# A fill of an unused tile and a wait for it, between row gathers

### Which function is being tuned?

```python
x = x + _L0_gnn_ref(_layernorm(x), edge_index, ...)   # 4 heads of 64
x = x + _L0_ffn_ref(_layernorm(x)[None], ...)[0]
x = x + _L1_gnn_ref(_layernorm(x), edge_index, ...)   # 8 heads of 32
x = x + _L1_ffn_ref(_layernorm(x)[None], ...)[0]

# both _gnn_ref, with h = x @ W of shape (nodes, heads, width):
e = leaky_relu(a_src[src] + a_dst[dst])
e = exp(e - segment_max(e, dst)[dst])
alpha = e / segment_sum(e, dst)[dst]
msg = alpha[:, :, None] * h[src]
out = segment_sum(msg, dst)
```

### Which lines change?

Within `again`, which issues the gathers of all chunks but the first two, POOL fills an unused tile of 128x256 float32 with zeros ahead of every second lot, and waits until the fill is complete before it issues the next four gathers. That is 4 fills a chunk, 53 chunks a stage and two stages: 424 fills. Nothing reads the tile.

```diff
-    HELD = 4
-    assert tiles % T == 0 and N % 2 == 1 ...
+    HELD, REST = 4, 2
+    assert LOTS % REST == 0 and tiles % T == 0 and N % 2 == 1 ...
...
+        pad = c.sb("pad", [P, 2 * P])
...
+        paused = c.sem("paused")
...
+                def pause(n):
+                    nc.gpsimd.memset(pad[:, :], 0.0).then_inc(paused, 1)
+                    pool.wait_ge(paused, n)
+
                 def again(i, r):
                     pool.wait_ge(src_in[r], i * 16 + 32)
                     for q in range(LOTS):
                         pool.wait_ge(summed, i * (2 * T) + r * T + (q + 1) * LOT + RING * LOT)
                         pool.sem_inc(passed, 1)
+                        if q % REST == 0:
+                            pause(((2 * i + r) * LOTS + q) // REST + 1)
                         for u in range(LOT):
                             gather(r, q * LOT + u)
```

More of the change, by code:

```diff
@@ L1163, in sum_messages @@
     WC, AC = slice(DIM, DIM + H), slice(DIM, DIM + 2 * H)
-    HELD = 4
-    assert tiles % T == 0 and N % 2 == 1 and H % 4 == 0 and T % BANKS == 0 and LOTS % RING == 0 and LOTS % HELD == 0
+    HELD, REST = 4, 2
+    assert LOTS % REST == 0 and tiles % T == 0 and N % 2 == 1 and H % 4 == 0 and T % BANKS == 0 and LOTS % RING == 0 and LOTS % HELD == 0
     with Ctx(nc, name) as c:
```

### What did one profiled run look like?

One profiled execution on the slowest core, in us unless ns is written; L12 is line 12 of the kernel. 1 busy time (PEld: TensorE's weight loads), 2 busy tenths in 40 slices (PEclk: granted clock), 3 DMA queues, 4 the chain that ended last, 5 costly groups with the idle time before them and its releaser, 6 DMA issues. The chain is left out here.

```text
span 9537.4 us, 84666 instructions
## 1 busy us (share of the span) xinstructions
PE 7052.1 (74%) x22541; PEld 4066.6 (43%) x22541; DVE 6168.5 (65%) x17557; ACT 3421.3 (36%) x7448; POOL 5232.2 (55%) x5326
## 2 busy tenths in 40 slices
PE   0536666666668999999997577767667549999985
PEld 0422222222224555555556233333333346666654
DVE  7967777777776555555545788888888863333335
ACT  0313433433443333333334334444343453333324
POOL 0137777777771110010433777777777576777753
PEclk9768888888889999999998777777777759999998
DMA  3246666666671000000215676666666542222229
GB/s 102 73 136 214 215 216 218 214 214 214 216 219 58 27 27 20 25 27 27 28 23 145 200 219 213 216 217 218 214 217 219 182 132 61 67 71 66 66 70 318
DMA packets 665409, 1341.19 MB, mean 141 GB/s; under 512 B 202523, under 2 KB 401278, under 8 KB 664034
## 3 DMA queue, kind: packets, MB, share of 16 engines
q0 software_dynamic: 238688, 579.40, 23.8%
q1 hardware_dynamic: 399616, 730.71, 22.3%
q10 hardware_dynamic: 26626, 25.65, 0.8%
HBM read 711.27 MB, written 636.81 MB: 141 GB/s over the span
## 5 line engine op out<-in xcount | busy, mean ns | idle before, releaser
L1249 POOL DMA_INDIRECT g_acc<-htab,g1sm_src x1760 | 1755.2, 997 | 545.5 <-issue 492.0
L1249 POOL DMA_INDIRECT g_acc<-htab,g0sm_src x1760 | 1717.6, 976 | 588.1 <-issue 501.8
L1356 PE MATMUL g1sm_sump<-g_acc,g1sm_to 128*128 128x264 f32 x3520 | 1511.8, 535 | 410.5 <-DVE g_acc L1502 328.0
L1356 PE MATMUL g0sm_sump<-g_acc,g0sm_to 128*128 128x260 f32 x3520 | 1316.1, 467 | 384.6 <-DVE g_acc L1502 292.9
L1502 DVE TENSOR_TENSOR g_acc<-g_acc 128x256 f32<-128x256 f32 x3520 | 1462.0, 416 | 98.1 <-ACT g_acc L1287 30.1
L802 POOL DMA_INDIRECT re_rerows<-rtab,re_resrc x1024 | 986.8, 964 | 375.8 <-issue 294.7
L1356 PEld LDWEIGHTS g1sm_sump<-g_acc,g1sm_to 128*128 128x128 f32 x3520 | 663.4, 235 | 1215.9 <-DVE g_acc L1502 840.5
L1356 PEld LDWEIGHTS g0sm_sump<-g_acc,g0sm_to 128*128 128x128 f32 x3520 | 576.4, 205 | 1091.9 <-DVE g_acc L1502 742.4
L2383 DVE SCALAR_TENSOR_TENSOR g_acc<-f_yp,f_wgt,g_acc 128x256 f32<-128x256 f32 x784 | 342.6, 479 | 953.2 <-PE f_yp L2303 949.0
L2171 POOL DMA_DIRECT2D x<-g_acc x25 | 20.0, 799 | 1548.3 <-DVEq L2392 1396.9
L1525 DVE SCALAR_TENSOR_TENSOR g_acc<-g_acc,g1sm_side,g1sm_sump 128x264 f32<-128x264 f32 x1705 | 817.9, 480 | 0.2
(11 more groups left out here) (453 smaller groups left out, 9372.8 us busy)
## 6 DMA issues: line engine op xcount, KB each, us to landing
sums<-g_acc SPq DMA_DIRECT2D x440, 528.0 KB, 3.7
sums<-g_acc SPq DMA_DIRECT2D x440, 520.0 KB, 3.7
z<-k_arena SPq DMA_DIRECT2D x96, 512.0 KB
k_arena<-z SPq DMA_DIRECT2D x33, 1024.0 KB, 14.2
g_acc<-htab,g0sm_src POOLq DMA_INDIRECT x1760
g_acc<-htab,g1sm_src POOLq DMA_INDIRECT x1760
x<-g_acc POOLq DMA_DIRECT2D x48, 512.0 KB, 3.4
re_rerows<-rtab,re_resrc POOLq DMA_INDIRECT x1024
```

The source lines that it names most:

```text
L1249: nc.gpsimd.indirect_dma_start(slot[a][:, u, :], None, table, bass.IndirectOffsetOnAxis(ap=src[a][:, u:u + 1], axis=0)).then_inc(landed[a] ...
L1356: nc.tensor.matmul(sump[u % BANKS][:, 0:W], to[u // LOT % RING][:, u % LOT, :], slot[a][:, u, 0:W], start=True, stop=True).then_inc(summed, 1)
```

### What were the times without the change?

| what | value |
|---|---|
| median of 3 runs | 9536.18 us (9533.15 to 9544.1) |
| the profiled execution | 9539.16 us |
| its span in the profile | 9537.4 us |
| busy: PE, DVE, ACT, POOL | 7052.1, 6168.5, 3421.3, 5232.2 us |
| gathers of the first message stage, first to last start | 607.4 to 2859.9 us |
| gathers of the second message stage, first to last start | 5225.0 to 7515.1 us |
| granted TensorE clock, mean of the span | 0.867 |

### What happened to the run time?

Change in run time: +1.2%.

The changed kernel takes 9652.33 us in the median (9646.81 to 9656.32, 6 runs) against 9536.16 us (9533.15 to 9544.1, 6 runs) for the kernel before. The ratio is 1.012 with a 95% interval of 1.0107 to 1.0133: slower by 116.2 us, or 0.274 us for each of the 424 fills. The profiled execution has a span of 9648.6 us, 111.2 us longer than before.

What follows compares the result with a forecast made beforehand. The prediction took the message stages to be bound by GpSimd's issue of gathers, with nothing removed and 424 fills added at 0.42 us each, 178 us in all, for 9714 us, range 9640 to 9800.

Steps and rivals of the forecast that it cites:

- the stages are bound by GpSimd's issue: Both message stages: other engines are ahead of GpSimd, which starts a gather per 1.28 and 1.29 us, so added work moves the end.
- the next gather starts 0.29 us after a fill it waited for: Behind each fill: a GpSimd instruction that waited for GpSimd's own work started 7.3/25 = 0.29 us after it.
- a fill takes about 0.31 us: Each 128x256 fill: about 310 ns expected, from 98 ns for 128x1 and 204 for 128x128.
- the cost of one pause: Each fill with its wait between gathers: at least 0.31 us, up to 0.3 us more if issued behind the gather; taken as 0.42.
- The sum of 178 us: Both message stages: 424 fills at 0.42 us each add 178 us.
- the lower end of the same estimate: Each pause: at least the fill's own 0.31 us is added, the wait costing about what a gather pays after another gather.
- the bound of 0.25 us: Lower bound for a pause, with some overlap: 424 x 0.25 = 106 us.
- The way to the other side: Message-stage gathers: pauses spread transfers and win back about 150 us; with a cheap fill 9490 us; chance of over 0.2% faster 0.06.
- the stretching: Gathers average 0.03 to 0.05 us more than their 947 ns (1346 at most), about 150 us over 3392 gathers.

### Why was the prediction right?

The main cause: in both message stages GpSimd's chain of gathers sets the pace with no slack, and each fill with its wait puts 0.29 us more between two gathers (0.597 in place of 0.305). 424 of them make 124 us, of which 13 are given back by gathers that ran shorter; that leaves 111, and the time from first to last gather grew by 114 us in the two stages, the median of the kernel by 116.2 (9536.16 to 9652.33 us, ratio 1.012, 1.0107 to 1.0133).

- **That the stages are bound by GpSimd's issue** held. It said that the other engines are ahead of GpSimd, so that whatever GpSimd does between two gathers moves the stage's end. ScalarE's wait for the last gather of a chunk grew by 83.8 + 29.2 = 113.0 us, as much as the stages did. With the fill cut to 128x1 and every wait kept the kernel took 9545.40 us (+10.9), with 128x512 9738.77 us (+204.3). The number of interruptions was the same in all three; their length set the cost.
- **That the next gather starts 0.29 us after a fill it waited for** held: 0.27 us. **That a fill takes about 0.31 us** held too: 0.33 us.
- **The term that was mis-sized is the cost of one pause, taken as 0.42 us.** It rested on the thought that the fill might have to be issued behind the gather as a second gather has to, for up to 0.3 us more. The fill started within 0.01 us of the gather's end, so nothing of that was paid, and a pause measured 0.29 us in the trace, or 0.274 when the median's growth is shared out. The sum of 178 us was 62 too high; the lower end of the same estimate, the fill's own 0.31 us, would have given 131 and the bound of 0.25 us gave 106. The measured time lies 12 us above the lower end of the stated range (9640 us). What held it under the 131 was not an overlap, as this bound assumed: a pause measured 0.29 us in place of the 0.31 (7 us in all), and the gathers gave back 13 us on which the sum did not count. Without those 13 us it would still have come out in the range.
- **The way to the other side, that pauses might shorten the gathers that run over their 947 ns**, was real and small. The prediction put the stretching at about 150 us, of which a pause might win back all; in the trace it is 139 us (1717.6 + 1755.2 us of gathers less 3520 x 0.947). The gathers' own time fell by 35.2 us in the second stage but grew by 22.7 in the first. That is why the first stage lost 85.0 us and the second 29.2, with 212 pauses each. The prediction found nothing that ties this to the pace; the last section shows what goes with it.
- The fall of the transfer rate (213 to 207 GB/s in a stretch of the first stage) and of VectorE's busy share follow from the slower gathers. TensorE's granted clock there is 0.82 in place of 0.87 of full speed, between its two levels of 1.2 and 2.4 GHz; the stage's growth is accounted for without it. With the fill cut to 128x1 the clock in the same stretch is 0.82 too, and that kernel was only 10.9 us slower.
- The wait is the smaller part of a pause. With the same fills and the wait put off to the next fill, eight gathers later, the kernel took 9600.25 us (+65.7): the gather then starts 0.16 us after the fill, so the wait is 0.11 of the 0.30 us. The Trainium skill, GPSIMD Engine Reference, section "Instruction dispatch", says that an instruction's completion holds back what waits on its semaphore and not the next GpSimd instruction; the 0.16 against 0.27 us agree with it. No run here shows the gather start before the fill has ended.

### What carries over to other kernels?

Ask first whether the engine in whose stream an instruction is put ever waits for another: here GpSimd started a gather per 1.28 us with nothing but 0.30 us of issue between two, and so every pause counted, 424 times. The price of an instruction put between two gathers is the gap between them with it less the gap that was there anyway (0.60 less 0.30 us), not the sum of its own issue, run and wait. Where an engine's instructions run longer when they meet another's, an added pause also moves the two against each other, and two stages with the same pauses can lose 85 and 29 us.

### What did the runs show of the hardware that was not expected?

**A gather that starts while VectorE is in an instruction with both inputs in SBUF runs longer, until that instruction is nearly done.** Two gathers of the kernel after with what VectorE ran, in order of time:

```profile
2014.11 1.23 POOL L1251 DMA_INDIRECT g_acc<-htab,g0sm_src  x1 [0.30 <-issue]
2014.12 0.40 DVE L1510 TENSOR_TENSOR g_acc<-g_acc 128x256 f32<-128x256 f32 x1
...
2015.36 0.48 DVE L1533 SCALAR_TENSOR_TENSOR g_acc<-g_acc,g0sm_side,g0sm_sump 128x260 f32<-128x260 f32 x1
...
2015.65 0.95 POOL L1251 DMA_INDIRECT g_acc<-htab,g0sm_src  x1 [0.30 <-issue]
```

The first gather meets the multiply of the messages, whose two inputs lie in SBUF, with 2014.52 - 2014.11 = 0.41 us of it to go, and takes 0.28 us longer than 0.95. The second starts inside the addition, which has one input in PSUM, and takes its 0.95 us. Over all the traces, counting VectorE's multiplies, scans and additions with two SBUF inputs and at least 128 columns that run 0.04 us after a gather's start and have more than 0.15 us left from that start ("wait put off": GpSimd waits for a fill only ahead of the next one):

```
kernel                 gathers over 947 + 30 ns   of them begun in such an instruction
before                 1076                       1027
128x256, wait          1017                       1007
128x1, wait             889                        841
128x512, wait          1049                       1012
128x256, wait put off   961                        904
128x512, wait put off  1070                       1066
```

Of the 21120 gathers in the six traces 6660 were begun so, and 5857 of these ran more than 30 ns over 947; of the other 14460 only 205 did, 181 of them in the shorter instructions with two SBUF inputs that are left out of the count. Of the 4695 gathers begun as deep in one with an input in PSUM none was stretched. The stretch is the time left less 0.127 us in the multiplies and less 0.190 us in the scans, with a median deviation of 2 ns.

Most of the 803 exceptions, 662, lie where the VectorE instruction began less than 0.05 us ahead of the gather or after it: there only 681 of 1343 gathers were stretched, and elsewhere 5176 of 5317. Of the multiplies that began within 0.05 us of a gather's start, 484 left the gather its 0.95 us, and they themselves ended 0.45 to 0.47 us after its start, wherever they had begun: they lasted up to 0.50 us, against mostly 0.38 to 0.43 at other times. So one of the two gives way, and it can be VectorE.

A pause therefore also moves the gathers against VectorE's order of work, and they meet its two-input instructions more often or less. From the kernel before to the changed one the time over 947 ns of the gathers in the table's last column, with the few begun so and not stretched, grew by 20.4 us in the first stage and fell by 34.9 in the second, of +22.7 and -35.2 for all gathers; 13 us are left in all. This is read from traces, and no kernel was run that changes VectorE's inputs alone. The Trainium skill, SBUF — State Buffer, section "Who interferes with whom", says that a VectorE instruction with two SBUF inputs contends with a GpSimd instruction that reads SBUF, over a read interface that they share; a gather takes its row numbers from an SBUF tile, and the rows above agree. The same section infers that such a VectorE instruction leaves descriptor generation alone; that does not carry over to gathers by index, whose records are stretched here by 0.28 us in the rows above. Which part of a gather waits, the reading of its row numbers or another, the traces do not show.

**Behind a fill a gather starts sooner than behind another gather.** After a gather the next one starts 0.30 us later, after a fill of 0.33 or 0.54 us only 0.16 us, where it doesn't wait for it. That part of its issue runs under the fill is one reading; that a gather leaves more to be done behind it than a fill does is another. No run here separates them, and without the wait no fill shorter than 0.33 us was run.
